# Where an attention step's row sums stand among its spreads: twelve in pairs, or eight singly

**Profile.** The page is one execution under the profiler, slowest core; times in us unless marked ns, Lnnn a source line. Parts: engine busy times, 40 slices in busy tenths (PEclk is TensorE's granted clock), DMA queues, the critical chain, the costliest instruction groups (busy, mean ns, idle before and its releaser), DMA issues. The chain is left out here.

```text
span 3551.4 us, 58128 instructions
## 1 busy us (share of the span) xinstructions
PE 2657.1 (75%) x15797; PEld 2077.3 (58%) x15797; DVE 2442.3 (69%) x6652; ACT 1264.4 (36%) x4451; POOL 2550.3 (72%) x2669
## 2 busy tenths in 40 slices
PE   5588877888887856676766766746888888888887
PEld 3466666666666645555554545535666666666665
DVE  6677888778787834444344344436999999998898
ACT  4211111111111111111111111114777777777776
POOL 5577777777777757777777777747777777777772
PEclk7799999999999978888888888867999999999999
DMA  4344444444444435555555555534444444444442
GB/s 127 115 116 116 117 121 116 118 117 117 117 117 120 117 89 139 139 137 135 139 140 139 136 139 137 139 84 108 119 115 119 117 117 116 116 117 116 114 117 55
DMA packets 280833, 424.80 MB, mean 120 GB/s; under 512 B 116420, under 2 KB 198994, under 8 KB 280658
## 3 DMA queue, kind: packets, MB, share of 16 engines
q0 software_dynamic: 126560, 337.39, 35.3%
q1 hardware_dynamic: 108146, 52.96, 5.5%
q10 hardware_dynamic: 46080, 33.90, 3.0%
HBM read 373.01 MB, written 51.00 MB: 119 GB/s over the span
## 5 line engine op out<-in xcount | busy, mean ns | idle before, releaser
L808 POOL DMA_INDIRECT big<-msg,idx x1664 | 1580.7, 950 | 539.6 <-issue 518.6
L1117 PE MATMUL bank<-big,OH 128*128 128x257 f32 x3328 | 951.6, 432 | 272.1 <-DMA big<-msg,idx 272.1
L1321 POOL DMA_INDIRECT big<-msg,gidx x882 | 835.9, 948 | 328.7 <-issue 260.9
L1117 PEld LDWEIGHTS bank<-big,OH 128*128 128x128 f32 x3328 | 683.3, 215 | 404.6 <-DMA big<-msg,idx 290.4
L1441 DVE TENSOR_REDUCE cmax<-bank 128x4 f32<-128x512 f32 x882 | 603.4, 687 | 95.1 <-PE bank L1768 83.7
L1686 ACT ACTIVATE big<-big,pr 128x64 f32<-128x64 f32 x2684 | 651.1, 340 | 0.0
L1783 PE MATMUL bank<-big,OH 128*128 128x260 f32 x1764 | 581.8, 442 | 8.9 <-ACT big L1686 5.4
L1768 PE MATMUL bank<-mixedT,sel 108*128 108x128 bf16 x3528 | 363.7, 232 | 88.3 <-ACT mixedT L1679 45.5
L1768 PEld LDWEIGHTS bank<-mixedT,sel 108*128 108x128 bf16 x3528 | 273.8, 104 | 224.0 <-DVE cmax L1441 81.9
L1783 PEld LDWEIGHTS bank<-big,OH 128*128 128x128 f32 x1764 | 322.9, 212 | 39.8 <-ACT big L1686 14.8
L1147 PEld LDWEIGHTS bank<-OH 128*98 128x98 f32 x1664 | 186.0, 167 | 146.1 <-DVE OH L972 86.8
(11 more groups left out here) (267 smaller groups left out, 3777.2 us busy)
## 6 DMA issues: line engine op xcount, KB each, us to landing
big<-msg,idx POOLq DMA_INDIRECT x1664, 2.8
big<-msg,gidx POOLq DMA_INDIRECT x882
msg<-y ACTq DMA_DIRECT2D x64, 130.0 KB
msg<-y ACTq DMA_DIRECT2D x64, 128.0 KB
root<-y ACTq DMA_DIRECT2D x64, 128.0 KB
root<-root SPq DMA_DIRECT2D x64, 128.0 KB, 2.1
xw<-in_x SPq DMA_DIRECT2D x64, 128.0 KB, 2.5
x<-x1n ACTq DMA_DIRECT2D x64, 128.0 KB
```

What stands on the lines that cost most here:

```text
L808: pool.indirect_dma_start(out=G[:, j, k, 0:D], out_offset=None, in_=msg[0:NODES, :], in_offset=bass.IndirectOffsetOnAxis(ap=idx[:, j, k:k ...
L1117: ins = pe.matmul(pagg[j][:, 0:D + 1], OH[:, j, k, :], G[:, j, k, 0:D + 1], start=(k == 0), stop=False)
L1321: pool.indirect_dma_start(out=G[:, j, k, 0:D + HEADS], out_offset=None, in_=msg3[0:NODES, :], in_offset=bass.IndirectOffsetOnAxis(ap=gidx[ ...
```

**Starting point.**

| what | us |
|---|---|
| median of 3 runs | 3551.32 (3545.57 to 3558.17) |
| profiled execution, its time / its span | 3553.19 / 3551.4 |
| VectorE busy between 2900 and 3100 us | 180.39 of 200 |
| TensorE matmul busy there, granted clock 0.92 | 163.89 of 200 |
| ScalarE busy there | 153.10 of 200 |
| GpSimd busy there | 148.69 of 200 |
| one step, from own scores (2899.84) to own scores (2922.46) | 22.6 |

**Reference program.**

```python
feats = jnp.einsum('nf,hfo->hno', x, W)
s_self = jnp.einsum('hno,ho->hn', feats, a_self)
s_neigh = jnp.einsum('hno,ho->hn', feats, a_neigh)
z = s_self[:, edge_row] + s_neigh[:, edge_col]
e = jnp.where(z > 0, z, LEAKY_ALPHA * z) * adj_val[None, :]
def seg_softmax(e_h):
    m = jax.ops.segment_max(e_h, edge_row, num_segments=N)
    ex = jnp.exp(e_h - m[edge_row])
    s = jax.ops.segment_sum(ex, edge_row, num_segments=N)
    return ex / s[edge_row]
alpha = jax.vmap(seg_softmax)(e)
out = jax.vmap(aggregate)(alpha, feats) + bias[:, None, :]   # aggregate: segment_sum of alpha * feats[edge_col]
```

**Patch.** Eight sums instead of twelve are issued in their own step, one behind each of the spreads 10 to 17. The other ten follow one behind each of the spreads 0 to 9 of the next step. The wait for the merge moves from spread 11 to spread 10. The steps without scores (the last ones) have the same single placing.

```diff
-    SUMS_NOW = 12
+    SUMS_NOW = 8
...
                     if k == 9 and scores:
                         own_scores(n2, b, sets, uses(R, m + 2))
-                    if k == 10 and m and not scores or k == 11 and m and scores:
+                    if k == 10 and m:
                         pe.wait_ge(S3["merged"], s)
-                    if k >= 11 and scores:
-                        for q in range(2):
-                            if now:
-                                sum_rows(s, done, j, now.pop(0), scores, largest)
-                    if k >= 10 and largest and not scores:
+                    if k >= 10 and largest:
                         sum_rows(s, done, j, now.pop(0), scores, largest)
                 while now:
                     sum_rows(s, done, j, now.pop(0), scores, largest)
```

**Outcome.** About level: a run takes 0.26% less time than it did.

| | before | after |
|---|---|---|
| median of 19 runs, us | 3551.32 (3545.57 to 3558.17) | 3540.69 (3532.15 to 3549.29) |
| span of the profiled execution | 3551.4 | 3544.0 |

The ratio is 0.9974, with a 95% interval of 0.9967 to 0.9981: 10.6 us or 0.26% faster. The prediction had 3574 us.

A forecast was written before the change was run, and what follows sets the result against it. VectorE was taken as the tight engine, waiting almost only for TensorE's spreads. Later merge +1.8 and step's end -1.2 gave +0.6 us a step, +27 us over some 45 steps, a little less: 3574 us, 3546 to 3596 in 8 of 10 cases.

The forecast's parts named there:

- The merge: VectorE's merge of the step before waits for the last of ten sums, now behind spread 9: 1.8 us later than now.
- The last four maxima: End of a step: they would come every 0.8 to 1.07 us instead of 1.16, gaining about 1.2 us, at most 1.6.
- The balance of both: Later merge, +1.8 us, against the gain at the end of a step, -1.2 us: +0.6 us a step.
- The first sum's wait for the scaled rows: Now at spread 10 rather than 11; said to cost little, as VectorE has other work then.
- VectorE was said to bind the steps: In the attention steps VectorE is the tight engine, busy 90% of the time, waiting almost only for TensorE's spreads.
- slack of about 2 us: GpSimd's gathers would start later too but keep about 2 us of slack, an estimate.
- over some 45 steps +27 us: The +0.6 us a step taken over some 45 attention steps: +27 us in all, leading to 3574 us.
- TensorE's waits for ScalarE: Places where a wait takes up a moved sum, making the +27 us a little less; no separate size given.
- The rival that was named: Merge delay largely hidden, 0.8 us, step's end gives 1.6 us: 3515 us; faster by over 0.3% had chance 0.12.
- bound of 3534 us by the gathers' pace: In the rival case, gathers at some 22.2 us a step would hold the kernel at about 3534 us.

**Why the prediction was wrong.**

The forecast was 3574 us, some 23 us slower than before; the kernel came out 10.6 us faster. The main cause of the measured gain of 10.6 us: the changed order lets TensorE's granted clock fall less often, and that gains more than the order itself loses. Between 2600 and 3500 us the clock went from 0.93 to 0.97; what its falls cost went from 1.23 to 0.35 us a step, 0.88 us gained, while a step at full clock became 0.70 us slower (21.79 to 22.49). Seven extra transposes a step that nobody reads, put into TensorE's pauses, brought the old order to 3525 us and the new one to 3528 us, in a series of runs where the old kernel took 3556: with the pauses filled, no advantage was left. With the gathers also cut from 18 to 17 a step, which leaves a part of the result out, the old order took 3510 us and the new 3520.

Point by point:

- The merge was said to come 1.8 us later, because it waits for the last of ten sums, now behind spread 9. It came 1.80 us later, measured from spread 0 (10.69 against 8.89 us). Right.
- The last four maxima were said to gain 1.2 us from single sums. At full clock they gained 1.1 to 1.2 us (4.36 to 4.47 us down to 3.23). Right.
- The balance of both, +0.6 us a step, was +0.70 us at full clock. With twelve sums still in their own step, but singly behind the spreads and the merge left early, two steps at full clock took 20.8 and 20.6 us, so the parts were some -1.1 and +1.8. The sum held at full clock only.
- The first sum's wait for the scaled rows was said to cost little. The page after has 3.5 us of idle time ahead of all the sums. Right.
- VectorE was said to bind the steps and the gathers to keep a slack of about 2 us. Between 2600 and 3500 us VectorE never waited for gathered rows after the change, but the slack was much smaller: GpSimd begins a gather each 1.25 us, 22.5 us for 18, and a step took 23.02 us in the mean before and 22.84 after. A step of 21.8 us is shorter than that, so not every step could be: with TensorE's pauses filled the old order's mean stopped at 22.45 us, and VectorE waited for gathered rows. The size of the slack was wrong.
- The step that failed is the one that took this balance over all steps, "over some 45 steps +27 us". It priced every step by rows at full clock and left out that 25 of 45 steps before had a stretch at 1.2 GHz, and that in 24 of them one fell just behind the own scores, next to the pauses that the change's moved sums fill (after, none did; 16 steps of 45 had one at their start, where 11 had before). Nothing in the sum had the clock as a term. The sign was there: a granted clock of 0.92 in the stage. In place of +0.6 us a step over all steps the runs show +0.70 at full clock and -0.88 from the clock, together -0.18. The forecast named a place where a sum costs less, TensorE's waits for ScalarE, and one moved sum did fill such a pause of 0.65 us; what it left out is that the pause had a price in the clock.
- The rival that was named, a hidden merge delay and a larger gain at the end of a step, is not what happened either: the merge waited 1.0 us in every step. Its bound of 3534 us by the gathers' pace took 22.2 us for that pace and fits a step of 22.6 us before; the pace was 22.5 us, the mean step 23.0, and three kernels that ran at that pace took 3522 to 3527 us.

The Trainium skill, "TensorE: Matmul & The Clock Gate", in the section "A second HAM failure mode: psum-queue depth-cycling", tells of a kernel in which TensorE "micro-idles between MM groups frequently enough" that its clock swings between half and full. The trace agrees: pauses of 0.6 to 1.0 us in a TensorE that is busy 80% to 86% of a step, and stretches with a granted clock of 0.52. By that account a prediction would have asked which pauses the moved sums fill.

What stays open: why the stretches at a step's start changed as they did, from 11 of 45 steps, most of them long, to 16, most of them short. With transposes behind spread 9 alone the old order still had them, in every second step or so; with the pauses at the step's start filled as well, the old order had a stretch somewhere in 16 of 45 steps and the new order none. How the two places act on each other was not taken apart, nor was which of the four moved sums keeps the clock up: the single sums without them left it at 0.93. In the closing step, the ten sums left over and one more stretch at the lower clock (0.87 against 0.95 in the mean) go with the 2.8 us given back there; their shares were not separated.

**What to carry to other kernels.**

Read a step's length by step, with the granted clock beside it, before a mean is put into a sum: a mean of 23.0 us was here a mix of 21.8, 23.1 and 25.5 us, and the change acted on the mix. When work is moved between places of an engine's order, ask what pauses it fills and what pauses it opens, not only who waits for whom; a filled pause can be worth more than the work's own time. And before a gain is promised, look for the next bound: three different edits of the kernel before (seven transposes a step over several pauses; four transposes behind spread 9 alone; single sums at a step's end with the merge left early) ended within 5 us of each other (3522 to 3527 us), at 22.5 us a step, because GpSimd's 18 gathers take that long; in each of them VectorE waited for gathered rows.

**What the runs showed of the hardware.**

Work that nothing needs made the kernel faster: four fp32 transposes of 128 by 128 a step, behind one spread, took it from 3556 to 3527 us. What a stretch at 1.2 GHz cost depended on where it fell: 0.8 us for one at the start of a step in the changed order (23.3 against 22.5 us), 1.3 us for one behind the own scores before (23.1 against 21.8), 3.7 us where a longer one (2887.1 to 2893.9) covered a step's start and a second one followed behind the own scores (25.5 against 21.8). These are the commonest lengths of such steps; others cost a little more or less.

The extra instructions were transposes. Seven of them a step, among other matmuls, went with a rise of the granted clock from 0.97 to 1.00 in the changed order, so these fp32 ones, which the profile lists as MATMUL, did hold the clock where a pause did not. The Trainium skill, "TensorE: Matmul & The Clock Gate", "Part 4: PE-mode transpose", says that in transpose mode the full clock "doesn't engage", as a transpose does not count as busy time of TensorE in the same way. The profile names no mode; for the transposes of this kernel the measurement is the other way, and it decides.
